# Two normalised graph layers on 64 graphs: the kernel's opening written anew

## The chip, the cores and the metric

The kernel runs on one core of a Trainium2 chip. The metric is the device time of one execution in microseconds. The engines are TensorE (PE in the profile), VectorE (DVE), ScalarE (ACT), GpSimd (POOL) and SyncE (SP), which here only issues loads and stores. All numbers are float32 (fp32); "fp32r" is the rounded form in which split numbers are held.

## The reference

There are 64 graphs of 128 nodes with 128 features. Cut to what matters (one graph h; the batch norms of the convolutions, the biases and the adjacency's layout are left out):

```python
h = maximum(layernorm(x), 0)
c = relu(bn1(conv1(h)))                        # 1 tap, 128 -> 128
x_conv = relu(bn2(conv2(c)) + h)               # 17 taps along the nodes
s = h @ w_se.T + b_se                          # 3 coordinates per node
A = exp(-squared_distance(s)) * adj
x_nmp = A @ relu(h @ w_msg.T + b_msg)
r, z = sigmoid(gates of [x_conv, x_nmp] and of h)
x = x + (1 - z) * tanh(n-gate with r) + z * h
h2 = maximum(layernorm(x), 0)
out = x + adj @ (h2 @ w_l1) + b_l1
```

## The kernel before

The graphs go in 16 groups of four, so most tiles are 128 x 512. Two groups p = 2t and q = 2t + 1 make a pair. The program is an opening and eight steps. In step t the front of groups a = 2t + 2 and b = 2t + 3 runs (turn, conv1, messages, coordinates, distances, neighbour sums), the middle of groups 2t and 2t + 1 (the 17-tap convolution and the gates), and the back of groups 2t - 2 and 2t - 1 (second layer). The opening runs the fronts of groups 0 to 3, prepares the weights and, in this version, ends with the middle of groups 0 and 1.

The order on every engine is written out by hand: each engine has a function `opening()` and a function `step(t)` and executes its list strictly in order. Semaphores connect the engines; `have(eng, s, n)` waits until s has reached n.

Precision: products are split. A float32 matrix is rounded by ScalarE into a "hi" part, and VectorE computes the "lo" part as the residue; a product is three matmuls (L262 to L264): hi by hi, lo by hi, hi by lo. `hidden` (L552) reads a turned group from PSUM twice, into h_hi and hT; `hidden_lo` (L810) makes h_lo. `split_hi`/`split_lo` do it for the field of the convolution (cx_hi, cx_lo), `round_w`/`split_w` for its weights in five parts (conv_hi, conv_lo), and the gates' weights have gate_hi, gate_lo.

The 17-tap convolution works on four phases of the nodes and is rewritten so that nine products (X22, X12, X21, X23, X32, X11, X13, X31, X33, with four or five taps each) suffice. For that, sums of weights are made first (GpSimd, L1103 to L1110) and differences of the conv1 output (GpSimd, `pre`, five passes per pair, written to px and ac). `scaled_first`, `scaled_third`, `between` and GpSimd's `sums` (four passes of 512) combine the products, `conv_out` and `conv_lo_out` finish them.

`normalise1` takes the statistics of a group of x on VectorE, `scale1` on GpSimd raises the variance to the power -0.5 (rs), `shift1` and ScalarE's `first` (four activations for a group) apply it; `apply1` does so on VectorE for groups 0 and 1. `pairs` takes the three coordinates out of PSUM, squares and sums them and writes the pair rows; `rows_turn` on TensorE turns these, `left_rows` and `right_rows` read them, `distances` multiplies them, `decay` is the exponential and `masked` the product with the adjacency. `rows_turn(g)` must be done before `pairs(g + 1)` overwrites the pair rows. `neighbour_sums` writes the bank that `sums_hi` and `sums_lo` read; `gates_h(0)` waits for the second `sums_lo` before its last three matmuls. `gates` on VectorE and ScalarE, with `blend_start` and `blend_end`, compute the recurrent unit.

`keep_clock(n)` issues n matmuls of the identity whose result isn't used. The tensors `h2` are two pieces of `work`, where the convolution's weights lie in the opening; the gates' weights are loaded into the slots of x groups 5 to 7, so those groups are loaded after the gates' weights are split (L244).

Of the kernel before, what the change touches and what calls it, by code (L numbers as in the profile page):

```python
# [4 lines left out]
F32 = mybir.dt.float32  # L5
# [33 lines left out]
def gnn_kernel(nc, x_in, adj_in, vec_in, early_in, conv_in, gate_in, late_in, bias_in, out):  # L39
    ctx = ExitStack()  # L40
    with ctx:
# [68 lines left out]
        sv = sb("sv", [128, GG, S + 1])  # L110
# [39 lines left out]
        wsum_set, w_rounded, w_split = map(sem, ("wsum_set", "w_rounded", "w_split"))  # L150
# [40 lines left out]

        def turn_bank(g):
            return pI if g == 1 else pF
# [17 lines left out]
        W_SUMS = (2, 2, 3, 0, 0)  # L211
# [10 lines left out]
        def _(sp):  # L222
# [18 lines left out]
            load_x(4)  # L241
            for g in range(4, ARING):
                load_adj(g)
# [16 lines left out]
        def _(pe):  # L260
# [79 lines left out]
            def neighbour_sums(g):  # L340
# [7 lines left out]
                for j in range(GG):  # L348
                    last = pe.matmul(graph(rows_bank(g), j), graph(msg[g % 2], j), graph(att[g % 2], j), start=True, stop=True)
# [66 lines left out]
            def opening():  # L416
                pe.wait_ge(ident_set, 1)
                keep_clock(17)
                x_turn(0)
                x_turn(1)  # L420
                keep_clock(9)
                conv1(0)
                conv1(1)
                messages(0)
                pe.wait_ge(w_split, 1)
# [3 lines left out]
                rows_turn(0)  # L429
# [3 lines left out]
                distances(0)  # L433
                rows_turn(1)
                pe.wait_ge(w_split, 3)
                product(pQ, 0, X21, four(M21, True))
                x_turn(2)
                distances(1)
                neighbour_sums(0)
                pe.wait_ge(cxlo_set, 3)  # L440
                product(pQ, 1, X23, four(M23)).then_inc(f_done[1], 1)
                conv1(2)
                messages(2)
                x_turn(3)
                neighbour_sums(1)
                pe.wait_ge(s1_set, 1)
                product(pP, 0, X32, four(M32)).then_inc(f_done[2], 1)
                conv1(3)
                messages(3)
                pe.wait_ge(w_split, 5)  # L450
                pe.wait_ge(cxlo_set, 5)
                pe.wait_ge(t_set, 1)
                product(pQ, 0, X11, four(A0, True))
                rows_turn(2)
                product(pQ, 1, X13, four(A2)).then_inc(f_done[3], 1)
                distances(2)
                pe.wait_ge(s32_set, 1)
                rows_turn(3)
                product(pP, 0, X31, four(A1))
                distances(3)  # L460
                neighbour_sums(2)
                product(pP, 1, X33, four(A3)).then_inc(f_done[4], 1)
                neighbour_sums(3)
                for g in range(2):
                    gates_h(g)
                    gates_n(g)
                    gates_c(g)
# [65 lines left out]
        def _(act):  # L533
# [5 lines left out]
            def round_w(k):  # L539
                have(act, wsum_set, W_SUMS[k])  # L540
                act.activation(conv_hi[:, W_PARTS[k]], conv[:, W_PARTS[k]], ACT.Copy).then_inc(w_rounded, 1)
# [10 lines left out]
            def hidden(g):  # L552
                have(act, hT_placed, g + 1)
                act.activation(half(h_hi, g), turn_bank(g)[:], ACT.Relu).then_inc(hhi_set, 1)
                have(act, zh_set, g - 3)
                act.activation(half(hT, g), turn_bank(g)[:], ACT.Relu).then_inc(hT_set, 1)

# [13 lines left out]
            def messages(g):  # L571
                have(act, s_set, g + 1)
                have(act, nmp_done, g - 1)
                act.activation(msg[g % 2].rearrange("p (g d) -> p g d", g=GG), ms[:, :, 0:D], ACT.Relu)\
                   .then_inc(msg_set, 1)
# [65 lines left out]
            def gates(t):  # L641
# [10 lines left out]
                if t == 0:  # L652
                    first(4)
                    first(5)
# [4 lines left out]
            def opening():  # L659
                act.dma_start(vec[:], vec_in).then_inc(vec_loaded, 16)  # L660
                act.dma_start(late[:], late_in).then_inc(late_loaded, 16)
# [4 lines left out]
                hidden(0)  # L666
                hidden(1)
# [3 lines left out]
                round_w(0)  # L671
                conv1_out(1)
                split_hi(0, 0)
                messages(0)
                round_w(1)
                split_hi(0, 1)
                left_rows(0)
                messages(1)
                round_w(2)
                decay(0)  # L680
                split_hi(0, 2)
                left_rows(1)
                first(2)
                first(3)
                scaled_first(0)
                round_w(3)
                hidden(2)
                decay(1)
                round_w(4)
                sums_hi(0)  # L690
                conv1_out(2)
                hidden(3)
                split_hi(0, 3)
                split_hi(0, 4)
                messages(2)
                sums_hi(1)
                act.wait_ge(gate_loaded, 16)
                act.activation(gate_hi[:], gate, ACT.Copy).then_inc(gate_rounded, 1)
                scaled_third(0)
                conv1_out(3)  # L700
                messages(3)
                left_rows(2)
                decay(2)
                left_rows(3)
                split_hi(1, 0)
                split_hi(1, 1)
                decay(3)
                sums_hi(2)
                split_hi(1, 2)
                sums_hi(3)  # L710
                gates(0)
# [66 lines left out]
        def _(dve):  # L778
# [36 lines left out]

            def pairs(g):
# [119 lines left out]
            def gates(t):  # L936
# [5 lines left out]
                if t == 0:  # L942
                    sums_lo(3)
                if t == 0:
                    normalise1([4, 5])
# [270 lines left out]
```

## Time and the profile before

| | us |
|---|---|
| median of 3 runs | 382.32 (381.64 to 383.23) |
| the profiled execution | 385.51 |
| its span, first to last instruction | 383.4 |
| TensorE busy | 345.2 |
| VectorE busy | 285.2 |
| ScalarE busy | 208.3 |
| GpSimd busy | 175.4 |
| mean granted TensorE clock | 0.942 of full |

The span is what the trace covers; 2.1 us of the execution's time lie outside it. Times in the rows are from the start of the span.

### The profile page before, as it was taken

How to read it: one execution, taken by the hardware profiler on the slowest of the kernel's cores; microseconds unless marked ns; L12 is line 12 of the kernel's file. 1: busy time of each engine (PE TensorE's matmuls, PEld its weight loads, DVE VectorE, ACT ScalarE, POOL GpSimd, SP SyncE). 2: the span in 40 equal slices, each digit the busy share in tenths (PEclk: the TensorE clock that was granted, in tenths of full speed). 3: DMA queues.
4: the chain of work that ended last, by engine and by line, in shares of the span. 5: the costliest groups of instructions: out<-in, count | busy, mean ns of one | idle time of the engine just before them, and what ended most of it. 6: DMA issues, size and time to landing. Idle time of an engine off the chain costs nothing.

```text
span 383.4 us, 6302 instructions
## 1 busy us (share of the span) xinstructions
PE 345.2 (90%) x2196; PEld 314.9 (82%) x2196; DVE 285.2 (74%) x736; ACT 208.3 (54%) x402; POOL 175.4 (46%) x140
## 2 busy tenths in 40 slices
PE   7777956979999899999999999989999999989935
PEld 7776856759998899889987999889988998989725
DVE  3596878778877997698878887798758976743571
ACT  1545823485854586548745785458545835261422
POOL 7762336211890369224952298028901592153031
PEclk9875989998999999999999999999999999999955
DMA  7600020000130013000210031002100010000001
GB/s 257 264 3 0 0 85 0 0 3 0 57 109 2 1 41 122 6 0 30 100 39 1 2 110 56 0 2 68 44 1 2 0 57 0 3 29 27 0 0 56
DMA packets 7807, 15.10 MB, mean 39 GB/s; under 512 B 992, under 2 KB 1376, under 8 KB 7648
## 3 DMA queue, kind: packets, MB, share of 16 engines
q1 hardware_dynamic: 7488, 14.56, 10.9%
q8 instruction: 18, 0.29, 0.3%
q10 hardware_dynamic: 288, 0.14, 0.1%
q14 instruction: 13, 0.11, 0.1%
HBM read 10.50 MB, written 4.19 MB: 38 GB/s over the span
## 4 chain that ended last, share of the span: by engine, by line
issue 45%; POOL 32%; DVE 9%; PE 7%; ACT 5%; DMA 1%; SPq 0%; POOLq 0%; ACTq 0%; DVEq 0%
POOL work L1116 5%; POOL rs L1074 4%; POOL ac L769 3%; POOL base L1126 3%; POOL base L1128 3%; POOL px L773 3%; POOL base L1132 2%; POOL px L771 2%; POOL px L766 2%; POOL rs L1069 2%; DMA x_ring<-x_in 1%; ACT hn L548 1%; POOL px L763 1%; DVE cx_lo L862 1%; DVE st L786 1%
## 5 line engine op out<-in xcount | busy, mean ns | idle before, releaser
L1074 POOL TENSOR_TENSOR rs<-ve,neg_half 128x4 f32<-128x4 f32 x16 | 16.2, 1010 | 98.7 <-DVE ve L903 98.7
L262 PE MATMUL pP<-cx_hi,conv_hi 128*128 128x256 f32 x176 | 54.2, 308 | 4.1 <-DVE cx_lo L862 4.1
L264 PE MATMUL pP<-cx_hi,conv_lo 128*128 128x256 f32 x176 | 52.0, 296 | 0.0
L263 PE MATMUL pP<-cx_lo,conv_hi 128*128 128x256 f32 x176 | 52.0, 295 | 0.0
L262 PE MATMUL pQ<-cx_hi,conv_hi 128*128 128x256 f32 x144 | 46.0, 319 | 4.1 <-issue 3.6
L1069 POOL TENSOR_TENSOR rs<-ve,neg_half 128x8 f32<-128x8 f32 (+1 forms) x9 | 16.4, 1825 | 63.6 <-DVE ve L793 63.6
L263 PE MATMUL pQ<-cx_lo,conv_hi 128*128 128x256 f32 x144 | 43.2, 300 | 0.0
L264 PE MATMUL pQ<-cx_hi,conv_lo 128*128 128x256 f32 x144 | 43.2, 300 | 0.0
L262 PEld LDWEIGHTS pP<-cx_hi,conv_hi 128*128 128x128 f32 x176 | 34.1, 194 | 4.4 <-issue 2.5
L596 ACT ACTIVATE work<-work,nb,rs 128x128 f32<-128x128 f32 x64 | 26.3, 483 | 15.0 <-DVE nb L907 15.0
L862 DVE TENSOR_TENSOR cx_lo<-px,cx_hi 128x576 fp32r<-128x576 f32 x32 | 34.0, 1082 | 0.6 <-ACT cx_hi L537 0.6
L264 PEld LDWEIGHTS pP<-cx_hi,conv_lo 128*128 128x128 f32 x176 | 34.2, 194 | 0.0
L263 PEld LDWEIGHTS pP<-cx_lo,conv_hi 128*128 128x128 f32 x176 | 34.2, 194 | 0.0
L262 PEld LDWEIGHTS pQ<-cx_hi,conv_hi 128*128 128x128 f32 x144 | 28.9, 201 | 4.8 <-issue 3.7
L1116 POOL TENSOR_TENSOR work<-work,late 128x512 f32<-128x512 f32 x16 | 23.1, 1442 | 14.8 <-DVE pair L838 11.2
L263 PEld LDWEIGHTS pQ<-cx_lo,conv_hi 128*128 128x128 f32 x144 | 28.9, 201 | 0.0
L264 PEld LDWEIGHTS pQ<-cx_hi,conv_lo 128*128 128x128 f32 x144 | 28.9, 201 | 0.0
L923 DVE SCALAR_TENSOR_TENSOR xc_lo<-base,xc_hi 128x512 fp32r<-128x512 f32 x16 | 17.1, 1068 | 12.8 <-ACT xc_hi L606 12.8
L616 ACT ACTIVATE work<-pNR,rz_b 128x512 f32<-128x512 f32 x16 | 11.0, 687 | 26.4 <-PE pNR L264 26.4
L853 DVE TENSOR_TENSOR att<-att,adj_ring 128x512 f32<-128x512 f32 x16 | 23.6, 1474 | 1.7 <-ACT att L587 1.3
L548 ACT ACTIVATE hn<-x_ring,nb,rs 128x128 f32<-128x128 f32 x56 | 22.3, 483 | 1.6 <-DVE nb L799 1.6
L537 ACT ACTIVATE cx_hi<-px 128x576 fp32r<-128x576 f32 x32 | 20.8, 676 | 2.3 <-POOL px L763 2.3
(233 smaller groups left out, 1018.0 us busy)
## 6 DMA issues: line engine op xcount, KB each, us to landing
x_ring<-x_in SPq DMA_DIRECT2D x16, 256.0 KB, 2.6
adj_ring<-adj_in SPq DMA_DIRECT2D x16, 256.0 KB, 3.1
out<-x_ring SPq DMA_DIRECT2D x16, 256.0 KB, 2.0
work<-conv_in SPq DMA_DIRECT2D x1, 1088.0 KB, 7.7
x_ring<-gate_in SPq DMA_DIRECT2D x1, 576.0 KB, 8.0
work<-bias_in SPq DMA_DIRECT2D x1, 132.0 KB, 7.6
early<-early_in SPq DMA_DIRECT2D x1, 129.5 KB, 3.2
late<-late_in ACTq DMA_DIRECT2D x1, 128.0 KB, 3.4
```

The costliest lines, as they stand in the source:

```text
L262: pe.matmul(acc, w_hi, m_hi, start=start, stop=False)
L263: pe.matmul(acc, w_hi, m_lo, start=False, stop=False)
L264: return pe.matmul(acc, w_lo, m_hi, start=False, stop=stop)
L537: act.activation(cx_hi[:, CX_PARTS[k][0]:CX_PARTS[k][1]], cx_source(k), ACT.Copy).then_inc(cxhi_set, 1)
L548: last = act.activation(graph(hn[g % 2], j), xs(g, j), ACT.Identity, bias=nb1[:, i:i + 1], scale=rs1[:, i:i + 1])
L596: last = act.activation(graph(h2[g % 2], j), graph(x1[g % 2], j), ACT.Relu, bias=nb2[g % 2][:, j:j + 1], scale=rs2[g % 2][:, j:j + 1])
L853: dve.tensor_tensor(att[g % 2], att[g % 2], adjs(g), ALU.mult).then_inc(att_set, 1)
L862: dve.tensor_tensor(cx_lo[:, part], cx_source(k), cx_hi[:, part].bitcast(F32), ALU.subtract)\
L923: dve.scalar_tensor_tensor(xc_lo[:, 2 * e:2 * e + 2], base[e][:], 0.0, xc_hi[:, 2 * e:2 * e + 2].bitcast(F32), ALU.max, ALU.subtract)\
L1069: pool.tensor_tensor(rs1[:, lane], ve1[:, lane], neg_half[:, lane], ALU.pow).then_inc(rs1_set, 1)
L1074: pool.tensor_tensor(rs2[g % 2][:], ve2[g % 2][:], neg_half[:, 0:GG], ALU.pow).then_inc(rs2_set, 1)
L1116: pool.tensor_tensor(x1[g % 2].rearrange("p (g d) -> p g d", g=GG), x1[g % 2].rearrange("p (g d) -> p g d", g=GG), l1_bias, ALU.add).then_ ...
```

## The change

Only the openings change, and what they call.

- SP: x of group 1 is loaded ahead of `early`; `late` is loaded by SP behind x of group 4 instead of by ScalarE at the start.
- GpSimd: `scale1([0])` and `scale1([1])` are placed among the vector constants; the weight sums don't wait for hn; the third weight sum (of the odd parts) moves to VectorE. The residue of the gates' weights moves from VectorE to GpSimd, behind `sums(0)`.
- TensorE: 15, 3 and 5 clock matmuls instead of 17 and 9, in other places. The nine products come ahead of rows, distances and neighbour sums of groups 0 and 1. The rows, distances and neighbour sums of groups 2 and 3 stand among the gates of groups 0 and 1.
- VectorE: `pairs` is divided into `coordinates` (which frees the PSUM bank) and `pair_rows`; sv has two buffers. The finishing of the convolution and the blend of group 0 are interleaved with the fronts of groups 2 and 3; `normalise1([6, 7])` stays last.
- ScalarE: `hidden` is divided into two functions; `first(4)` and `first(5)` move ahead of the last of the gates. The messages of groups 2 and 3 go to the h2 pieces, when the convolution's weights there have been read.

```diff
             load_x(0)
+            load_x(1)
             sp.dma_start(early[:], early_in).then_inc(early_loaded, 16)
-            load_x(1)
...
             load_x(4)
+            sp.dma_start(late[:], late_in).then_inc(late_loaded, 16)
...
+        def msg_of(g):
+            return (h2 if 1 < g < 4 else msg)[g % 2]
...
-        W_SUMS = (2, 2, 3, 0, 0)
+        W_SUMS = (2, 1, 0, 0, 0)
```

TensorE's opening after the change:

```python
keep_clock(15); x_turn(0); keep_clock(3); x_turn(1)
conv1(0); conv1(1); messages(0); keep_clock(5)
product X22 (w_split 1, cxlo 1); messages(1)
product X12 (w_split 2, cxlo 2)
product X21 (w_split 3); product X23 (cxlo 3)
product X32 (s1_set)
product X11 (w_split 4, cxlo 4, t_set); x_turn(2)
product X13 (w_split 5, cxlo 5)
rows_turn(0); conv1(2)
product X31 (s32_set); messages(2); x_turn(3); product X33
rows_turn(1); conv1(3); distances(0); distances(1)
messages(3); neighbour_sums(0); neighbour_sums(1)
gates_h(0); gates_n(0); gates_c(0)
rows_turn(2); gates_h(1); distances(2); rows_turn(3); gates_n(1)
distances(3); neighbour_sums(2); gates_c(1); neighbour_sums(3)
```

VectorE's opening after the change (one call after another):

```python
normalise1([0]); normalise1([1]); apply1(0); early_lo; apply1(1)
hidden_lo(0); hidden_lo(1); odd weight sum; bias_r
split_lo(0, 0); split_w(0); coordinates(0); split_w(1); split_lo(0, 1)
split_w(2); coordinates(1); split_lo(0, 2); normalise1([2, 3])
split_w(3); split_lo(0, 3); between(0); shift1([2, 3])
split_w(4); split_lo(0, 4); pair_rows(0); hidden_lo(2); pair_rows(1)
hidden_lo(3); right_rows(0); coordinates(2); right_rows(1)
masked(0); masked(1); coordinates(3)
conv_out(0, 0); sums_lo(0); conv_lo_out(0, 0)
conv_out(0, 1); sums_lo(1); conv_lo_out(0, 1)
pair_rows(2); pair_rows(3); right_rows(2); normalise1([4, 5])
blend_start(0); masked(2); right_rows(3); shift1([4, 5])
split_lo(1, 0); split_lo(1, 1); masked(3); blend_end(0); sums_lo(2)
split_lo(1, 2); split_lo(1, 3); sums_lo(3); split_lo(1, 4); normalise1([6, 7])
```

ScalarE's, from the first split of the field:

```python
split_hi(0, 0); round_w(0); round_w(1); messages(0); split_hi(0, 1)
round_w(2); split_hi(0, 2); messages(1); round_w(3); split_hi(0, 3)
scaled_first(0); round_w(4); split_hi(0, 4); gate_hi; first(2)
scaled_third(0); hidden(2); first(3); left_rows(0); conv1_out(2)
hidden(3); left_rows(1); messages(2); conv1_out(3); decay(0); decay(1)
messages(3); conv_round(0, 0); sums_hi(0); conv_round(0, 1); sums_hi(1)
split_hi(1, 0); hidden_gate(0); left_rows(2); reset_gate(0); decay(2)
update_gate(0); left_rows(3); candidate(0); decay(3)
split_hi(1, 1); split_hi(1, 2); sums_hi(2); first(4); split_hi(1, 3)
hidden_gate(1); first(5); reset_gate(1); sums_hi(3); update_gate(1); split_hi(1, 4)
```

GpSimd's, behind the weight sums: `pre(0, 1)` to `pre(0, 5)`, `scale1([2, 3])`, `sums(0)`, gate_lo, `pre(1, 1)` to `pre(1, 3)`, `scale1([4, 5])`, `pre(1, 4)`, `pre(1, 5)`.

## Rows read from the trace of the kernel before

**Rows 1.** The page: busy time, share of the span, instructions.

```profile
PE 345.2 (90%) x2196; PEld 314.9 (82%) x2196; DVE 285.2 (74%) x736; ACT 208.3 (54%) x402; POOL 175.4 (46%) x140
```

**Rows 2.** Stretches: their length, busy time (instructions) of each engine, granted clock, DMA.

```profile
27.00:39.00 12.00, 9.61 (x48) 8.65 (x48) 7.70 (x14) 7.44 (x16) 4.58 (x4) 0.57 0.00 0
...
66.70:80.60 13.90, 13.90 (x57) 10.88 (x56) 10.12 (x32) 7.28 (x14) 2.09 (x1) 0.92 0.00 0
80.60:124.70 44.10, 41.05 (x270) 37.80 (x270) 35.13 (x101) 27.86 (x56) 20.50 (x14) 0.96 0.11 37
124.70:165.70 41.00, 39.82 (x270) 36.56 (x269) 34.19 (x92) 25.49 (x50) 20.98 (x14) 1.00 0.12 40
```

**Rows 3.** TensorE in order of time: start, duration, operation, idle time before, releaser.

```profile
1.51 6.92 PE L283 MATMUL pP<-ident 128*128 128x128 f32 x34 [1.51 <-POOL ident L1055]
...
15.00 0.48 PE L262 MATMUL pH<-h_hi,early_hi 128*128 128x512 f32 x1
...
51.63 0.36 PE L262 MATMUL pQ<-cx_hi,conv_hi 128*128 128x256 f32 x1 [3.57 <-issue]
...
52.18 0.42 PE L262 MATMUL pQ<-cx_hi,conv_hi 128*128 128x256 f32 x1
52.39 0.41 PE L263 MATMUL pQ<-cx_lo,conv_hi 128*128 128x256 f32 x1
...
66.74 0.77 PE L262 MATMUL pNR<-h_hi,gate_hi 128*128 128x512 f32 x1
...
80.59 0.66 PE L293 MATMUL pF<-ident,hn 128*128 128x128 f32 x4
...
86.63 0.76 PE L262 MATMUL pH<-h_hi,early_hi 128*128 128x512 f32 x1 [3.06 <-DVE h_lo L813]
```

**Rows 4.** VectorE, then GpSimd, in order of time, 18 to 32 us.

```profile
18.67 1.28 DVE L862 TENSOR_TENSOR cx_lo<-c,cx_hi 128x288 fp32r<-128x288 f32 x1 [0.32 <-ACT cx_hi L537]
...
25.86 0.76 DVE L862 TENSOR_TENSOR cx_lo<-px,cx_hi 128x576 fp32r<-128x576 f32 x1
...
30.45 0.69 DVE L845 TENSOR_TENSOR right<-pZ,vec 64x512 fp32r<-64x512 f32 x1
...
18.23 1.40 POOL L763 TENSOR_TENSOR px<-c 128x576 f32<-128x576 f32 x1 [0.96 <-ACT c L567]
19.59 1.61 POOL L766 TENSOR_TENSOR px<-c 128x560 f32<-128x560 f32 x1
24.90 2.55 POOL L1069 TENSOR_TENSOR rs<-ve,neg_half 128x8 f32<-128x8 f32 x1 [3.69 <-DVE ve L793]
...
30.27 1.38 POOL L773 TENSOR_TENSOR px<-ac,px 128x560 f32<-128x560 f32 x1
```

**Rows 5.** VectorE, then GpSimd, in order of time, 46 to 48 us.

```profile
46.22 1.14 DVE L827 CAST svx<-sv 128x16 fp32r<-128x16 f32 x1
...
46.04 1.29 POOL L1128 TENSOR_TENSOR base<-base,s 128x512 f32<-128x512 f32 x1
```

**Rows 6.** VectorE, ScalarE and GpSimd in order of time: single durations.

```profile
3.39 0.88 DVE L786 BATCH_NORM_STATS2 st<-x_ring 128x6 f32<-128x128 f32 x4 [3.39 <-DMA x_ring<-x_in]
...
7.19 0.88 DVE L786 BATCH_NORM_STATS2 st<-x_ring 128x6 f32<-128x128 f32 x4 [2.31 <-DMA x_ring<-x_in]
...
22.30 1.64 DVE L786 BATCH_NORM_STATS2 st<-x_ring 128x6 f32<-128x128 f32 x8
...
24.73 1.22 DVE L867 TENSOR_TENSOR conv_lo<-work,conv_hi 128x1024 fp32r<-128x1024 f32 x1
...
17.39 0.77 ACT L567 ACTIVATE c<-pQ,bn_b,bn_a 128x512 f32<-128x512 f32 x1
...
34.16 3.19 ACT L548 ACTIVATE hn<-x_ring,nb,rs 128x128 f32<-128x128 f32 x8 [0.75 <-DVE nb L799]
...
11.01 2.36 POOL L1103 TENSOR_TENSOR work<-work 128x1024 f32<-128x1024 f32 x1 [1.24 <-DVE hn L806]
```

More of the change, by code:

```diff
@@ L432, in opening @@
                 product(pP, 1, X12, four(M12, True)).then_inc(f_done[0], 1)
[L433 to L434 removed]
                 pe.wait_ge(w_split, 3)
                 product(pQ, 0, X21, four(M21, True))
[L437 to L439 removed]
                 pe.wait_ge(cxlo_set, 3)
                 product(pQ, 1, X23, four(M23)).then_inc(f_done[1], 1)
+                pe.wait_ge(s1_set, 1)
+                product(pP, 0, X32, four(M32)).then_inc(f_done[2], 1)
@@ L442, in opening @@
+                pe.wait_ge(w_split, 4)
+                pe.wait_ge(cxlo_set, 4)
+                pe.wait_ge(t_set, 1)
+                product(pQ, 0, X11, four(A0, True))
+                x_turn(2)
+                pe.wait_ge(w_split, 5)
+                pe.wait_ge(cxlo_set, 5)
+                product(pQ, 1, X13, four(A2)).then_inc(f_done[3], 1)
+                rows_turn(0)
                 conv1(2)
+                pe.wait_ge(s32_set, 1)
+                product(pP, 0, X31, four(A1))
                 messages(2)
@@ L444, in opening @@
                 x_turn(3)
-                neighbour_sums(1)
[L446 to L453, printed above, removed]
+                product(pP, 1, X33, four(A3)).then_inc(f_done[4], 1)
+                rows_turn(1)
+                conv1(3)
@@ L454, in opening @@
+                distances(0)
+                distances(1)
+                messages(3)
+                neighbour_sums(0)
+                neighbour_sums(1)
+                gates_h(0)
+                gates_n(0)
+                gates_c(0)
                 rows_turn(2)
-                product(pQ, 1, X13, four(A2)).then_inc(f_done[3], 1)
+                gates_h(1)
                 distances(2)
-                pe.wait_ge(s32_set, 1)
                 rows_turn(3)
-                product(pP, 0, X31, four(A1))
+                gates_n(1)
@@ L460, in opening @@
                 distances(3)
                 neighbour_sums(2)
-                product(pP, 1, X33, four(A3)).then_inc(f_done[4], 1)
+                gates_c(1)
                 neighbour_sums(3)
[L464 to L467, printed above, removed]
             def step(t):
@@ L670, in opening @@
                 conv1_out(0)
-                round_w(0)
+                hidden_full(1)
                 conv1_out(1)
                 split_hi(0, 0)
+                round_w(0)
+                round_w(1)
                 messages(0)
-                round_w(1)
                 split_hi(0, 1)
-                left_rows(0)
[L678 to L690, printed above, removed]
+                round_w(2)
+                split_hi(0, 2)
+                messages(1)
+                round_w(3)
+                split_hi(0, 3)
+                scaled_first(0)
+                round_w(4)
+                split_hi(0, 4)
+                act.wait_ge(gate_loaded, 16)
+                act.activation(gate_hi[:], gate, ACT.Copy).then_inc(gate_rounded, 1)
@@ L691, in opening @@
+                first(2)
+                scaled_third(0)
+                hidden(2)
+                first(3)
+                left_rows(0)
                 conv1_out(2)
                 hidden(3)
-                split_hi(0, 3)
-                split_hi(0, 4)
+                left_rows(1)
                 messages(2)
-                sums_hi(1)
-                act.wait_ge(gate_loaded, 16)
-                act.activation(gate_hi[:], gate, ACT.Copy).then_inc(gate_rounded, 1)
-                scaled_third(0)
@@ L700, in opening @@
-                conv1_out(3)
-                messages(3)
+                conv1_out(3)
+                decay(0)
+                decay(1)
+                messages(3)
+                conv_round(0, 0)
+                sums_hi(0)
+                conv_round(0, 1)
+                sums_hi(1)
+                split_hi(1, 0)
+                hidden_gate(0)
                 left_rows(2)
+                reset_gate(0)
                 decay(2)
+                update_gate(0)
                 left_rows(3)
-                split_hi(1, 0)
+                candidate(0)
@@ L706, in opening @@
+                decay(3)
                 split_hi(1, 1)
-                decay(3)
+                split_hi(1, 2)
                 sums_hi(2)
-                split_hi(1, 2)
+                first(4)
+                split_hi(1, 3)
+                hidden_gate(1)
+                first(5)
+                reset_gate(1)
                 sums_hi(3)
-                gates(0)
+                update_gate(1)
+                split_hi(1, 4)
             def step(t):
```

141 lines of the change are left out of this document (79 added, 62 removed).

## The prediction

> **What bounds the kernel now.** I read the page's busy times first [rows 1]: TensorE is busy 90% of the span and no other engine is close. Then the table by stretches [rows 2]. From step 1 on TensorE is busy nearly all the time (39.8 of 41.0 us in step 2), so from there on the kernel can only shift. In the opening it is not: the mean granted clock from 27 to 39 us is 0.57, near the lower of its two levels (1.2 of 2.4 GHz), and VectorE and GpSimd carry the load. Then TensorE in order of time [rows 3]: product X11 starts at 51.63 behind 3.57 of idle time, the gates at 66.74, step 1 turns group 4 at 80.59 and stands still 3.06 us before conv1(4) at 86.63, released by VectorE's hidden_lo(4). What TensorE does from conv1(4) on is unchanged by the edit. So the time moves by what conv1(4) moves, and I follow the new orders to it.
>
> **Who holds whom.** cx_lo at 18.67, 288 wide, takes 1.28 us; it ends at 19.95, just after GpSimd's px of 18.23 ends at 19.63. The next px, begun at 19.59, takes 1.61 instead of 1.40 [rows 4]. A CAST of 16 elements takes 1.14 and ends at 47.36, with GpSimd's sum (46.04 + 1.29) [rows 5]. So a VectorE operation with two SBUF inputs, or a copy within SBUF, waits out a whole GpSimd pass, the next pass waits for it, and they alternate. VectorE reading PSUM (right, 0.69 in the middle of a pass) isn't held [rows 4]. The one exception that I see is the power for rs: a cx_lo ran beside it in 0.76, while that rs (2.55) had waited for the residue before [rows 4, 6].
>
> The Trainium skill, SBUF — State Buffer, section "Who interferes with whom", gives the same lock for every GpSimd instruction that reads SBUF, with no exception for rs. By it split_lo(0,3) would wait out an rs of about 1.6 us after the third norm, and the sum below would end some 1.3 us later, near 388.5. The cx_lo of 0.76 beside an rs shows the contrary, so it isn't in the sum.
>
> **The change, part by part.** All times are on the profile's clock; durations are start to start, some 0.1 less than what the rows list, from [rows 3 to 6]: a 1024-wide residue 1.13, a 640-wide 0.74, a 576-wide 0.67, 512 wide 0.61 to 0.69, statistics of two groups 2.5 (1.64 of them the first part), a px pass 1.4, a sum of 512 1.3, a sum of 1024 2.36, eight ScalarE norms 3.2, other operations of 512 columns 0.5 to 0.7 on either engine.
>
> *Loads and first norms.* x(1) is loaded second instead of third and late leaves the front. Before, group 1's statistics began at 7.19 [rows 6]. Bounds for the new start: 4.4 (1 us behind x(0) at 3.39) and 7.2; I take 5.0. rs(0) moves ahead of five vector constants (about 1.2 us), so hn(0) is there when the 15 clock matmuls (of 17 in 6.92 us) end, near 7.7, and hn(1) near 9. conv1(0) before stood behind nine clock matmuls, until 15.00; now it starts near 10.2. The second c1 half is written at 14.9 instead of 18.16 (17.39 plus 0.77). The five clock matmuls behind messages(0) end near 17.8, ahead of the first product's operands: free.
>
> *Weight sums on two engines.* GpSimd's third sum goes to VectorE (1.15) and GpSimd need not wait for hn. Both read SBUF, so they don't overlap; it saves 2.58 of GpSimd and costs VectorE 1.2. From 13.15 (conv1(0) at 10.2, its two readers and both hidden_lo, 0.6 to 0.9 each), VectorE has to do, up to the last cx_lo of the field: odd sum 1.15, bias 0.35, five weight residues 0.74 + 4 x 1.13, five field residues 0.36 + 4 x 0.67, norms 2.5, between 0.67, small ones 0.3: 13.3 us. Held by GpSimd: rest of a sum 0.3, five px 7.0, two of the four sums 2.6: 9.9. So the last field residue is at 36.4, and the first seven products run from 18.8 to 38.2; X11, the sixth, starts near 32 instead of 51.63. Up to here the new order is far ahead.
>
> *The pair rows behind the residues.* rows_turn(0) on TensorE now waits for pair_rows(0), which three GpSimd passes hold: two sums 2 x 1.3, and the gate residue, moved to GpSimd: 1152 wide, 2.36 x 1152/1024 = 2.66. With 0.65 of copies: 42.5. Queued behind rows_turn(0) are conv1(2) and X31, so TensorE stands from 38.2 to 42.5 and continues at the lower clock (after the idle time before 51.63 it fell likewise: 0.21 from one matmul of 256 columns to the next). hidden_lo(2) 0.65, conv1(2) 1.0, X31 12 x 0.21 = 2.5, messages(2) 0.9, turn 0.5, both reads 1.2: hT(3) at about 49.5.
>
> *To the gates.* hidden_lo(3) 0.7, conv1(3) 0.9, distances(0) 0.3, left_rows(1) 0.3, messages(2) 0.5, conv1_out(3) 0.7: 53.0. This last releases GpSimd's px for step 1, against which masked(0) and masked(1) alternate: 2 x (1.4 + 0.6), then coordinates(3): 57.1. From there a chain between VectorE and ScalarE that nothing else covers: conv_out, xc_hi, n_hi, n_lo, conv_lo, conv_out, xc_hi, n_hi, n_lo, nine at 0.5 to 0.7: 5.7, so n_lo(1) at 62.8. gates_h(0) has done six of nine matmuls by 59.4 and stands on it.
>
> *Fronts among the gates.* Rest of gates 0: 21 more matmuls of 512 columns, 4.9, and 1.3 for the clock that fell again (the 57 matmuls of the old gates' stretch took 13.9 [rows 2], or 0.24 each, but the first, behind an idle time, shows 0.77); rows_turn(2) at 69.2. pair_rows(3) waited for it, and behind it on VectorE stand its copies 0.65, right 0.65, statistics(4, 5) 2.5, blend_start(0) 2.0, masked(2) 0.65, right(3) 0.65: 76.4. distances(3) ends 76.8; TensorE had gates_h(1) and gates_n(1) (4.2) as cover for 7. Behind distances(3) on ScalarE: decay 0.6, two splits 1.15, sums_hi 0.6, first(4) 1.6, split 0.6, hidden_gate 0.6, first(5) 1.6, reset 0.6, sums_hi 0.6, update 0.6, split 0.6: 85.9. Then VectorE, in order: residue 0.65, statistics(6, 7) 2.5, blend_start(1) 2.0, hidden_lo(4) 0.65. conv1(4) near 91.5, against 86.63: **4.9 us later**. In plain sums: from the start of the gates to conv1(4) it was 19.9 us; now it is 28.7 from n_lo(1), because 10 us of VectorE work for groups 2 and 3 was moved behind that point.
>
> Moving first(4) and first(5) up (3.2 of ScalarE) and late to SP cost nothing by themselves: x_turn(4) has hn(4) at about 80.7, and late isn't read before step 1.
>
> *Sum.* Profiled execution: span 383.4 + 4.9 = 388.3, with the 2.1 outside it 390.4. That execution (385.51) is 3.2 above the median of 382.32, so the median comes to 387.2; I give **387.0**. Bounds: x(1) from 4.4 to 7.2 moves the sum by -0.3 to +1; the gate residue from nothing held to fully held, -2.7 to 0; two falls of the clock, each 0 to 1.5, so -2.8 to +1; the ends of the long chains about 2 either way. The likeliest case's own range is 383.5 to 391.
>
> **The rivals.**
> *Faster: the passes overlap.* If VectorE's residues in the first stretch weren't held by GpSimd (9.9 us from 15 to 36), everything behind is that much earlier: 387.2 - 9.9 = 377.3. It decides from 4.9 us of the waits saved. For it: the residues might start just ahead of a px pass, and the order of start decides. Against: [rows 4, 5] at every meeting. Chance 0.22, in which I count the milder savings from 7 us on.
> *No change: only the middle is shorter.* If pair_rows(0) slips in ahead of the gate residue and the clock stays up, 2.7 + 1.3 + 1 go: about 382. For it: the order of two queues at one moment decides. Against: two sums hold VectorE there first [rows 5]. Chance 0.17.
> *Slower still: the clock.* After each of four idle times of 3 to 6 us the matmuls run at half rate for as long as they did after 51.63, also in step 1, and conv1(4) starts a further 4 us late: 391. For it: 0.57 from 27 to 39 [rows 2]. Against: much of that time TensorE isn't what is waited for. Chance 0.08.
> *My forecast.* 0.53.
>
> **How the numbers follow.** Half a per cent, 1.9 us, is about what a measurement of this kernel can tell from no change: below 380.4 faster, above 384.2 slower. Faster 0.22, same 0.17, slower 0.61. The range leaves out about 0.12 below and 0.08 above: 378.5 to 391.5.
>
> **What the profile after would show.** Right: x statistics of group 1 near 5; c1's second half near 15; residues of 1.8 to 2.5 us alternating with px passes; last cx_lo of the field near 36; TensorE idle some 4 us before rows_turn(0), 3 us within gates_h(0), and 5 us or more before conv1(4) near 91; steps 2 to 7 at 41.0. **What would make it wrong.** The forecast fails if n_lo(1) comes before 58 (then conv1(4) is no later than it was), if residues keep their 1.13 beside px, or if ScalarE reaches hidden(4) before 81.

## The result and the profile after

| | before | after |
|---|---|---|
| median of 4 runs, us | 382.77 (381.64 to 385.43) | 388.67 (387.91 to 390.74) |
| profiled execution, us | 385.51 | 387.91 |
| its span, us | 383.4 | 386.0 |
| mean granted clock | 0.942 | 0.949 |

The ratio is 1.0137, with a 95% interval of 1.010 to 1.0174: slower by 5.2 us on the median of before (the medians of the four runs each lie 5.9 apart). The forecast was 387.0 in a range of 378.5 to 391.5, with 0.61 on slower.

The execution of before that the rows of the prediction come from was 2.7 us above that median. A second profile of the unchanged kernel (383.01 us, span 380.5) is what I compare with below. Two of the experiments, eight clock matmuls at both places and the earlier statistics, were profiled in a disturbed execution, so nothing is read from their traces. Three of the stops of TensorE in that second trace, the last one at conv1(4), in order of time (start, duration, operation, idle time before, releaser). Then its stretches from 14.2 us to the gates, on to conv1(4), step 1, and the end of the program from a turn of the second layer on (length, busy time and number of instructions of PE, PEld, DVE, ACT, POOL, granted clock, DMA):

```profile
18.56 0.55 PE L262 MATMUL pP<-cx_hi,conv_hi 128*128 128x256 f32 x1 [3.17 <-DVE cx_lo L862]
25.23 0.36 PE L262 MATMUL pP<-cx_hi,conv_hi 128*128 128x256 f32 x1 [2.05 <-DVE cx_lo L862]
...
84.55 0.47 PE L262 MATMUL pH<-h_hi,early_hi 128*128 128x512 f32 x1 [3.06 <-DVE h_lo L813]
...
14.20:64.76 50.56, 34.14 (x215) 31.70 (x214) 40.98 (x87) 25.45 (x47) 24.68 (x16) 0.86 0.09 29
64.76:84.55 19.79, 15.98 (x80) 12.69 (x79) 15.64 (x53) 12.05 (x23) 3.72 (x2) 1.00 0.01 1
84.55:125.54 40.99, 39.81 (x269) 36.56 (x269) 34.16 (x91) 25.48 (x50) 20.95 (x14) 1.00 0.13 40
...
359.97:380.50 20.53, 9.64 (x41) 8.12 (x39) 9.59 (x29) 5.90 (x12) 4.53 (x4) 0.57 0.07 26
```

The same stretches after the change, with the one from the turn of rows 0 to conv1(3), and one of 41 us as in [rows 2]:

```profile
14.20:57.76 43.56, 33.82 (x206) 30.69 (x205) 33.56 (x60) 21.70 (x39) 25.70 (x14) 0.83 0.11 37
57.76:90.24 32.48, 23.01 (x100) 17.78 (x99) 24.62 (x80) 15.80 (x32) 7.38 (x4) 0.87 0.00 1
90.24:132.31 42.07, 41.23 (x269) 38.03 (x269) 33.71 (x91) 25.37 (x50) 20.91 (x14) 0.96 0.12 39
...
41.00:49.45 8.45, 8.07 (x43) 7.24 (x43) 2.37 (x12) 2.14 (x4) 0.00 (x0) 0.70 0.29 95
...
127.00:168.00 41.00, 39.87 (x270) 36.62 (x269) 34.15 (x92) 25.48 (x50) 20.95 (x14) 1.00 0.12 40
...
366.69:386.00 19.31, 8.47 (x41) 7.15 (x39) 9.59 (x29) 5.90 (x12) 4.53 (x4) 0.68 0.07 27
```

The gates start 7.0 us earlier (57.76 against 64.76), but from there to conv1(4) it takes 32.5 us instead of 19.8, 12.7 more. Together conv1(4) is 5.7 us later (90.24 against 84.55). VectorE is busy for 58.2 us from 14.2 to conv1(4), against 56.6, and idle for 17.9, against 13.7: what was won before the gates is in part work that was moved behind them, and most of the 5.7 is new idle time of VectorE.

The span is 5.5 longer, but it isn't the same shift carried through. Step 1 takes 42.07 us instead of 40.99, behind the stop before conv1(4) and at a clock of 0.96 instead of 1.00. The later steps take 41.0 as before [rows 2]. The end takes 19.31 instead of 20.53, with the same 41 matmul records at a clock of 0.68 instead of 0.57. So 5.7 + 1.1 - 1.2 make the 5.5, and that conv1(4) and the span agree is partly chance.

VectorE of the changed kernel, from its first residue to the copies that release `rows_turn(0)`; these answer to [rows 4, 5]:

```profile
15.55 1.30 DVE L897 TENSOR_TENSOR cx_lo<-c,cx_hi 128x288 fp32r<-128x288 f32 x1 [0.76 <-ACT cx_hi L546]
16.77 2.00 DVE L902 TENSOR_TENSOR conv_lo<-work,conv_hi 128x640 fp32r<-128x640 f32 x1
...
18.77 2.36 DVE L902 TENSOR_TENSOR conv_lo<-work,conv_hi 128x1024 fp32r<-128x1024 f32 x1
21.06 1.96 DVE L897 TENSOR_TENSOR cx_lo<-px,cx_hi 128x576 fp32r<-128x576 f32 x1
22.94 2.41 DVE L902 TENSOR_TENSOR conv_lo<-work,conv_hi 128x1024 fp32r<-128x1024 f32 x1
...
25.35 0.74 DVE L897 TENSOR_TENSOR cx_lo<-px,cx_hi 128x576 fp32r<-128x576 f32 x1
...
29.57 0.75 DVE L897 TENSOR_TENSOR cx_lo<-px,cx_hi 128x576 fp32r<-128x576 f32 x1
...
33.51 1.82 DVE L897 TENSOR_TENSOR cx_lo<-px,cx_hi 128x576 fp32r<-128x576 f32 x1
35.26 1.24 DVE L858 TENSOR_TENSOR sq<-sv 128x12 f32<-128x12 f32 x1
...
36.73 1.13 DVE L862 CAST svx<-sv 128x16 fp32r<-128x16 f32 x1
37.89 2.53 DVE L864 TENSOR_TENSOR svx<-sv,svx 128x16 fp32r<-128x16 f32 x1
...
40.80 0.17 DVE L873 COPY pair<-svx 128x8 f32<-128x8 f32 x1
```

GpSimd over the same time:

```profile
18.05 2.01 POOL L798 TENSOR_TENSOR ac<-c 128x576 f32<-128x576 f32 x1
20.13 2.27 POOL L800 TENSOR_TENSOR px<-ac,px 128x576 f32<-128x576 f32 x1
22.36 1.90 POOL L802 TENSOR_TENSOR px<-ac,px 128x560 f32<-128x560 f32 x1
28.61 2.57 POOL L1115 TENSOR_TENSOR rs<-ve,neg_half 128x8 f32<-128x8 f32 x1 [4.35 <-DVE ve L822]
...
36.55 1.28 POOL L1177 TENSOR_TENSOR base<-base,s 128x512 f32<-128x512 f32 x1
37.78 2.61 POOL L1188 TENSOR_TENSOR gate_lo<-x_ring,gate_hi 128x1152 fp32r<-128x1152 f32 x1
```

Read the two in turn: 1.96 for a residue that takes 0.74 alone at 25.35, and a pass that takes 2.27 instead of 1.4. At 37.89 an operation on 16 elements takes 2.53, because gate_lo has just begun at 37.78; both end within 0.03 us of each other. TensorE's main stops from there to conv1(4), and conv1(3):

```profile
41.02 0.48 PE L333 MATMUL pZ<-ident,pair 128*128 128x128 f32 x1 [2.90 <-DVE pair L873]
49.45 0.50 PE L266 MATMUL pH<-h_hi,early_hi 128*128 128x512 f32 x1 [0.25 <-DVE h_lo L842]
...
62.00 0.50 PE L266 MATMUL pZ<-h_hi,gate_hi 128*128 128x512 f32 x1 [1.73 <-DVE n_lo L892]
...
80.05 1.95 PE L353 MATMUL pF<-att,work 128*128 128x128 f32 x8 [2.00 <-DVE n_lo L892]
83.50 1.09 PE L297 MATMUL pF<-ident,hn 128*128 128x128 f32 x4 [1.50 <-DVE n_lo L892]
90.24 0.62 PE L266 MATMUL pH<-h_hi,early_hi 128*128 128x512 f32 x1 [2.22 <-DVE h_lo L842]
```

After the stop before 41.02 the granted clock is 0.70 up to conv1(3).

### The profile page after: what moved, and what is told of

It reads as the page before. It is cut to its first block, busy times and chain, and to the rows that moved or that the text cites. A ratio compares the mean times of both kernels' runs of the same rounds, so it can differ in the third digit from the quotient of the medians.

```text
span 386.0 us, 6290 instructions
## 1 busy us (share of the span) xinstructions
PE 344.5 (89%) x2190; PEld 311.4 (81%) x2190; DVE 287.7 (75%) x736; ACT 208.1 (54%) x402; POOL 179.5 (46%) x140
## 4 chain that ended last, share of the span: by engine, by line
issue 43%; POOL 32%; DVE 12%; PE 7%; ACT 5%; DMA 1%; POOLq 0%; ACTq 0%; DVEq 0%
POOL work L1158 5%; POOL rs L1120 4%; POOL ac L798 3%; POOL base L1168 3%; POOL base L1170 3%; POOL px L802 3%; POOL rs L1115 3%; POOL base L1174 2%; POOL px L800 2%; POOL px L795 2%; DVE conv_lo L902 2%; DVE st L815 1%; POOL px L792 1%; DVE cx_lo L897 1%; DVE h_lo L842 1%
## 5 line engine op out<-in xcount | busy, mean ns | idle before, releaser
L1120 POOL TENSOR_TENSOR rs<-ve,neg_half 128x4 f32<-128x4 f32 x16 | 16.1, 1009 | 97.9 <-DVE ve L938 97.9
L266 PE MATMUL pQ<-cx_hi,conv_hi 128*128 128x256 f32 x144 | 44.9, 312 | 1.2 <-DVE cx_lo L897 0.6
L267 PE MATMUL pQ<-cx_lo,conv_hi 128*128 128x256 f32 x144 | 42.5, 295 | 0.0
L897 DVE TENSOR_TENSOR cx_lo<-px,cx_hi 128x576 fp32r<-128x576 f32 x32 | 35.4, 1123 | 1.3 <-ACT cx_hi L546 1.3
L266 PEld LDWEIGHTS pQ<-cx_hi,conv_hi 128*128 128x128 f32 x144 | 28.0, 195 | 1.9 <-issue 1.5
L267 PEld LDWEIGHTS pQ<-cx_lo,conv_hi 128*128 128x128 f32 x144 | 28.0, 195 | 0.0
L268 PEld LDWEIGHTS pQ<-cx_hi,conv_lo 128*128 128x128 f32 x144 | 28.0, 194 | 0.0
```

The costliest lines, as they stand in the source:

```text
L266: pe.matmul(acc, w_hi, m_hi, start=start, stop=False)
L267: pe.matmul(acc, w_hi, m_lo, start=False, stop=False)
L268: return pe.matmul(acc, w_lo, m_hi, start=False, stop=stop)
L897: dve.tensor_tensor(cx_lo[:, part], cx_source(k), cx_hi[:, part].bitcast(F32), ALU.subtract)\
L1120: pool.tensor_tensor(rs2[g % 2][:], ve2[g % 2][:], neg_half[:, 0:GG], ALU.pow).then_inc(rs2_set, 1)
```

## The experiments

Four theories stood against each other. *The place of the fronts*: the loss comes from the fronts of groups 2 and 3 standing among the gates. *The statistics*: it comes from those of groups 4 to 7, which VectorE makes behind the start of the gates. *The gate residue*: on GpSimd it holds the pair rows, and with them TensorE. *The clock*: it falls after TensorE's stop, and that costs. Against the first there is also *the sum*: VectorE's busy time up to hidden_lo(4), which contains its waits for GpSimd, sets conv1(4), whichever order its parts stand in. Every ratio is to the kernel before, of runs taken beside each other, with a 95% interval.

### The first part of the change alone: 0.998

The kernel before with x(1) early, the first norms early, the odd weight sum on VectorE (`W_SUMS = (2, 1, 0, 0, 0)`), 15, 3 and 5 clock matmuls, and `late` on SP. VectorE and ScalarE have the new order up to the first two residues, and everything behind is in the old order.

> The kernel before with only the first part of the change: loads, scale1, weight sums on two engines, clock matmuls, the order up to split_lo(0,1); rows, products and gates in the old order. Theory A: the first part is worth little, since before's second trace has conv1(0) at 12.31 already and X22 at 18.56 against 18.82: 382.5 (381.5 to 383.5). Rival C (the first part itself does harm, by the port waits from 15 to 24 us): 385 or more.

Measured: 0.9982 [0.9958, 1.0007], 382.73 us in 12 runs. conv1(0) starts at 10.18 us instead of 12.31, but the gates start at 65.06 (64.76 before) and conv1(4) at 84.96 (84.55). The two microseconds won at the start are gone by the first product, X22, which starts at 19.53 instead of 18.56: VectorE stands 2.50 us for ScalarE's hT before hidden_lo(1) and 1.45 for cx_hi before the first residue, and has the odd weight sum to do (1.21). The first part is neither gain nor loss.

### The gate residue held back: 1.0038

One line on GpSimd, ahead of gate_lo:

```diff
+                pool.wait_ge(pair_set, 2)
                 pool.tensor_tensor(gate_lo[:], gate, gate_hi[:].bitcast(F32), ALU.subtract).then_inc(gate_split, 1)
```

> The changed kernel, but GpSimd makes the residue of the gates' weights only when pair_rows(1) is done. Theory A and B: pair_rows(0) ends 2.4 us earlier and with it rows_turn(0), conv1(2), coordinates(3) and conv1(4); time 386.3 (385.5 to 387.5). Rival (TensorE's order has slack there): conv1(4) moves by under 0.7 us and the time by nothing that can be told, 388.7.

Measured: 1.0038 [1.0018, 1.0058], 383.95 us in 12 runs. VectorE of this kernel, where the 2.53 was:

```profile
36.73 1.11 DVE L862 CAST svx<-sv 128x16 fp32r<-128x16 f32 x1
37.88 0.17 DVE L864 TENSOR_TENSOR svx<-sv,svx 128x16 fp32r<-128x16 f32 x1
...
38.42 0.17 DVE L873 COPY pair<-svx 128x8 f32<-128x8 f32 x1
```

and the TensorE stop that follows, and the one before z of the gates:

```profile
38.65 0.33 PE L333 MATMUL pZ<-ident,pair 128*128 128x128 f32 x1 [1.41 <-DVE pair L873]
...
57.77 0.50 PE L266 MATMUL pZ<-h_hi,gate_hi 128*128 128x512 f32 x1 [1.73 <-DVE n_lo L892]
```

The pair rows are there 2.38 us earlier (38.59 against 40.97). From conv1(2) to conv1(3) it now takes 5.98 us (39.24 to 45.22) instead of 7.84 (41.61 to 49.45). Together conv1(3) is 4.23 us earlier, and conv1(4) 4.35 (85.89). This one wait gives back 1.0 of the 1.4 per cent, more than the expectation had for it (385.5 to 387.5 us). The gate residue, where it stood, is shown to be the larger part of the loss.

### Eight clock matmuls ahead of the turn: 1.0131

```diff
+                pe.wait_ge(s32_set, 1)
+                keep_clock(8)
                 rows_turn(0)
                 conv1(2)
-                pe.wait_ge(s32_set, 1)
```

> The changed kernel with eight clock matmuls ahead of rows_turn(0), in TensorE's idle time of 2.9 us. If the lower clock behind that idle time costs what the rows suggest, conv1(2) to x_turn(3) takes 4.3 instead of 5.9 us and conv1(4) comes 1.6 us earlier: 387.1 (386.3 to 387.8). If it costs nothing that is waited for: 388.7, or up to 0.5 more when the clock matmuls end after the pair rows.

Measured: 1.0131 [1.0108, 1.0155], 387.95 us. From conv1(2) at 42.19 to conv1(3) at 48.16 it takes 5.97 us, as if nothing had stood still, so n_lo(1) ends 1.3 us earlier (60.65). But conv1(4) starts at 90.34, where it was. The gain is lost between z of the gates and the turn of rows 2. The stretch from z to the end of the pair rows' copies, this kernel and the one with the gate residue held back:

```profile
60.71:68.09 7.38, 7.38 (x25) 5.58 (x25) 2.75 (x19) 0.71 (x3) 0.00 (x0) 0.78 0.00 0
```

```profile
57.77:63.65 5.88, 5.88 (x25) 4.48 (x25) 2.74 (x19) 0.70 (x3) 0.00 (x0) 1.00 0.00 0
```

The same 25 matmul records at 0.78 and at 1.00 of the clock. In this kernel z had waited 3.31 us, in the other 1.73. The lower clock has only changed places: in the changed kernel it was ahead of z, where the six matmuls of gates_h(0) took 2.5 us (57.76 to 60.27) and TensorE had to wait for n_lo anyway; here they took 1.6 (55.77 to 57.40), and the lower clock stands behind z, where nothing covers it.

### Clock matmuls at both places: 1.0126

As above, and in `gates_h(0)`, between its sixth matmul and the wait for n_lo:

```diff
+                    pe.wait_ge(ct_set, 1)
+                    for _ in range(8):
+                        pe.matmul(pQ[:, 0:N], ident[:], ident[:], start=True, stop=True)
                     have(pe, nlo_set, 2)
```

> e3_clock, with eight more clock matmuls in gates_h(0) where it waits 3.3 us for n_lo(1). In e3_clock the 1.3 us gained up to n_lo(1) were gone again at rows_turn(2) (6.7 us after it instead of 5.0). If the clock took them, they stay now: conv1(4) 1.3 to 1.8 us earlier, 386.5. If something else took them: 388.

Measured: 1.0126 [1.0092, 1.0161], 388.12 us, read from the times alone. The second set of clock matmuls gives nothing that can be told from the first alone, or from the changed kernel (1.0137). The clock as a cause by itself isn't borne out: whatever it costs, these matmuls didn't bring it back. That they filled the stop before z, and what the clock then was, isn't shown.

### The statistics of groups 4 to 7 earlier: 1.0068

```diff
                 pair_rows(1)
+                normalise1([4, 5])
                 hidden_lo(3)
...
                 pair_rows(2)
+                shift1([4, 5])
+                normalise1([6, 7])
                 pair_rows(3)
```

(and both taken out of their old places)

> The changed kernel, but the statistics of groups 4 and 5 stand in VectorE's idle time behind pair_rows(1), and those of 6 and 7 in that ahead of pair_rows(3). Theory A (what was moved behind the start of the gates loads VectorE up to hidden_lo(4)): distances(3) 2.5 us earlier, conv1(4) 4 to 5 us earlier, near 85.5; time 384 (383 to 385.5). Theory B (the loss is in the port waits and cold clock before the gates, the rest follows): less than 1.5 us gained, time 387 to 388.5.

Measured: 1.0068 [1.0045, 1.0091], 385.48 us. It halves the loss. In the changed kernel VectorE stands 5.91 us ahead of hidden_lo(3):

```profile
48.71 0.69 DVE L842 SCALAR_TENSOR_TENSOR h_lo<-pF,h_hi 128x512 fp32r<-128x512 f32 x1 [5.91 <-ACT hT L568]
```

and the statistics of groups 4 and 5 (2.5 us) can run there. This result too is read from the times alone, so that they ran in that stop is only argued.

### Both, and one variant: the gains don't add

With the wait for the pair rows and the early statistics together:

> The edits of e1_norms and e2_gate_wait together. If both gains add: 388.7 - 3.2 - 4.7 = 380.8 (380 to 382), faster than before. If TensorE's or ScalarE's chain takes over at conv1(4): 382 to 383.5.

Measured: 1.0088 [1.0054, 1.0122], 387.8 us: worse than the wait alone (1.0038) and no better than the early statistics alone (1.0068), where both branches of the expectation had 383.5 or less. Where it went, VectorE and TensorE of this kernel:

```profile
46.84 1.64 DVE L815 BATCH_NORM_STATS2 st<-x_ring 128x6 f32<-128x128 f32 x8 [5.44 <-DMA x_ring<-x_in]
...
50.01 0.79 PE L266 MATMUL pH<-h_hi,early_hi 128*128 128x512 f32 x1 [4.05 <-DVE h_lo L842]
```

x of group 5 is loaded only when the gates' weights have been split, since they lie in its slot. The wait put the split later, the statistics stood on the load, and hidden_lo(3) behind them, and TensorE stood 4.05 us before conv1(3). The one edit held back the load that the other one needed.

The same with GpSimd's first pass of step 1 behind masked(0) and masked(1):

> As e6_norms_gate, and GpSimd makes the px of step 1 only when masked(1) is done. masked(0) and masked(1) took 3.24 us beside the px passes instead of 1.3; coordinates(3) and all behind it come 1.9 us earlier: 1.5 to 2.5 us under e6_norms_gate. If the px then holds conv_lo_out and pair_rows instead: under 0.7 us gained or some lost.

Measured: 1.006 [1.0037, 1.0084], 386.63 us. coordinates(3) ends 1.4 us sooner, but the passes then meet conv_lo_out (1.59 us instead of 0.68), and n_lo(1) ends at 62.84 instead of 63.28. The two intervals overlap, so that this is better than the kernel without the edit isn't shown.

### The fronts of 2 and 3 ahead of the gates: 1.0163

TensorE's order (the other engines follow it):

```diff
                 neighbour_sums(0)
+                rows_turn(2)
                 neighbour_sums(1)
-                gates_h(0)
-                gates_n(0)
-                gates_c(0)
-                rows_turn(2)
-                gates_h(1)
                 distances(2)
                 rows_turn(3)
-                gates_n(1)
                 distances(3)
                 neighbour_sums(2)
-                gates_c(1)
                 neighbour_sums(3)
+                for g in range(2):
+                    gates_h(g)
+                    gates_n(g)
+                    gates_c(g)
```

> The changed kernel, but rows, distances and neighbour sums of groups 2 and 3 ahead of the gates again, on all engines; the nine products stay first. Theory A: the gates start later, near 66, but conv1(4) follows about 20 us after, near 86: 384.5 (383 to 386). Theory D (only the sum of VectorE's work and port waits counts, not where the fronts stand): 388 to 389.

Measured: 1.0163 [1.0132, 1.0194], 390.59 us, above both branches of the expectation (the profiled execution, 388.68, was the fastest of six). TensorE of this kernel stands where nothing of the gates covers:

```profile
61.09 0.48 PE L333 MATMUL pF<-ident,pair 128*128 128x128 f32 x1 [4.48 <-DVE pair L871]
66.25 0.48 PE L333 MATMUL pF<-ident,pair 128*128 128x128 f32 x1 [2.07 <-DVE pair L871]
...
91.78 0.47 PE L266 MATMUL pH<-h_hi,early_hi 128*128 128x512 f32 x1 [1.66 <-DVE h_lo L840]
```

With the fronts ahead, the gates start at 73.95 and conv1(4) at 91.78, later than with the fronts among the gates. But this edit moved more than the place. The first of these stops waits for the pair rows of group 2, and they now stand beside GpSimd's passes for step 1:

```profile
55.32 1.34 DVE L856 TENSOR_TENSOR sq<-sv 128x12 f32<-128x12 f32 x1
...
56.90 1.12 DVE L860 CAST svx<-sv 128x16 fp32r<-128x16 f32 x1
...
58.26 1.27 DVE L867 COPY pair<-svx 128x48 f32<-128x48 f32 x1
59.45 1.43 DVE L869 TENSOR_SCALAR pair<-svx 128x24 f32<-128x24 f32 x2
```

In the changed kernel the same four take 0.16, 0.17, 0.19 and 0.25 us (from 62.46 on), so 4.4 us of this chain are new waits for GpSimd, and VectorE is busy for 61.5 us up to conv1(4), against 58.2. Taking the fronts out of the gates was not a gain as a whole; whether their place by itself costs anything, this run doesn't show.

### A mended order: 1.0031, and two more

The wait for the pair rows; normalise1([4, 5]) ahead of pair_rows(3); update_gate(0) ahead of decay(2); masked(3) and sums_lo(2) ahead of split_lo(1, 1) and blend_end(0), and on ScalarE sums_hi(2) ahead of split_hi(1, 2); first(5) in step 1; normalise1([6, 7]) ahead of sums_lo(3).

> e2_gate_wait, with the statistics of groups 4 and 5 in VectorE's idle time ahead of pair_rows(3) (not where they wait for x of group 5), update_gate(0) ahead of decay(2), masked(3) and sums_lo(2) ahead of blend_end(0), the statistics of 6 and 7 in the wait for the last n_hi, and first(5) in step 1. If the last stretch is what I think, conv1(4) comes 4 to 6 us earlier than the 85.89 of e2_gate_wait: 379.5 (378 to 381), clearly under before. If a wait of TensorE or ScalarE takes over again, as in e6_norms_gate: 382.5 to 384.

Measured: 1.0031 [1.0002, 1.006], 384.24 us in 12 runs, slightly above both branches of the expectation. The profiled execution was the fastest of the twelve (381.24), 3.0 below their median, so its times are early ones. In it conv1(4) starts at 84.00, but TensorE now stands elsewhere, behind 2.5 us of statistics:

```profile
79.11 1.09 PE L297 MATMUL pF<-ident,hn 128*128 128x128 f32 x4 [5.01 <-DVE n_lo L893]
```

So one more run puts normalise1([6, 7]) behind the last split again:

> The version with the gate residue held back and the norms of 4 and 5 ahead, but with the statistics of groups 6 and 7 behind sums_lo(3) and the last splits again, as in the changed kernel. In the version before this one TensorE stood 5.01 us before x_turn(4) on an n_lo that ended at 78.96 behind 2.5 us of those statistics. Theory 'VectorE's summed work up to hidden_lo(4) sets conv1(4)': the statistics still stand ahead of hidden_lo(4), so n_lo(3) ends near 76.4 and x_turn(4) starts near 76.6 after 2.5 us of idle time, but conv1(4) stays within 0.7 of 84.0 with idle time in front of it instead, and the time is 383.9 to 384.6, ratio 1.002 to 1.004. Rival 'TensorE's stop before x_turn(4) sets it': conv1(4) comes 1.5 to 2.5 us earlier, 81.5 to 82.5, the time is 381.5 to 382.5 and the ratio is 0.996 to 0.999.

Measured: 1.0037 [1.0014, 1.006], 384.38 us in 12 runs. The stop before x_turn(4) shrinks from 5.01 to 2.98 us and one of 2.36 appears before conv1(4). From distances(3) to conv1(4) it takes 14.00 us (73.38 to 87.38) against 14.23 (69.77 to 84.00). The stop before x_turn(4) wasn't the loss: the time is as expected for that case (383.9 to 384.6). But the expectation's conv1(4) within 0.7 of 84.0 is missed by far. The two kernels have the same instructions up to distances(3), and this trace is there already 3.6 us late. From the turn of rows 0 to conv1(3) they show this (mended order, then this run):

```profile
39.49:46.08 6.59, 6.09 (x43) 5.50 (x43) 2.35 (x12) 2.14 (x4) 2.65 (x1) 1.00 0.14 40
```

```profile
39.34:47.51 8.17, 7.80 (x43) 6.98 (x43) 2.35 (x12) 2.14 (x4) 2.65 (x1) 0.73 0.22 67
```

The clock was granted differently to one and the same work; in this run it had fallen already in X13, ahead of the stop (its matmuls go from 0.30 to 0.41 us at 37.0, in the other trace they stay at 0.30). A further 1.5 us are lost from z to the turn of rows 2 (5.0 and 6.6 us), behind stops of 1.73 and 3.32. So a single trace may be 1.6 us off in one such stretch and 3.6 in the opening, and a difference of that size has to be read from the timed runs.

The last of these runs has the gate residue held back and GpSimd's passes 4 and 5 held until the third weight residue:

```diff
-                for k in range(1, 6):
+                for k in range(1, 4):
                     pre(pool, 0, k)
+                pool.wait_ge(w_split, 3)
+                for k in range(4, 6):
+                    pre(pool, 0, k)
```

> e2_gate_wait, with GpSimd's fourth and fifth px behind the third weight residue. Five residues wait for a px pass each in the changed kernel (7.5 us more than their size); now two of them don't: the third weight residue ends 2.5 us earlier and the last cx_lo of the field 1.2 to 2.5 us earlier, all behind it with it: 382.2 (381.3 to 383). If the wait only moves to the residues behind: 384.

Measured: 1.0035 [1.0006, 1.0064], 383.71 us. (The 7.5 us of the expectation for the five waits are 5.6 by the rows, as added up below.) The last field residue ends at 33.87 instead of 35.33 and n_lo(1) at 56.23 (57.71 with the first wait alone), but from z, after 3.32 us of idle time, to the copies it takes 7.48 us at a clock of 0.77, and conv1(4) is at 86.00, as with the first wait alone (85.89). That place doesn't tell all: conv1(6) starts 0.9 us earlier than with the first wait alone (126.97 against 127.90), since step 1 runs at the full clock, and from there to the end it takes 1.0 us more (254.9 against 253.9). The two spans are the same (381.9 and 381.8).

No version was faster than the kernel before.

## Why the prediction was right, by its own steps

| | forecast | after | second trace of before |
|---|---|---|---|
| second half of c1 written | 14.9 | 15.04 | |
| last field residue ends | 36.4 | 35.33 | |
| pair rows of group 0 | 42.5 | 40.97 | |
| hT(3) | 49.5 | 48.67 | |
| coordinates(3) end | 57.1 | 56.28 | |
| n_lo(1) ends | 62.8 | 61.94 | |
| distances(3) end | 76.8 | 75.02 | |
| conv1(4) starts | 91.5 | 90.24 | 84.55 |
| n_lo(1) to conv1(4) | 28.7 | 28.3 | |

**Sign and mechanism held.** The residues alternate with the passes, as [rows 4, 5] had let expect: the first five wait 0.85 + 1.18 + 1.14 + 1.21 + 1.19 = 5.6 us (their durations less 0.45, 0.82, 1.22, 0.75 and 1.22, which such tiles take alone), and nb and the last residue 1.08 + 1.07 beside the sums: 7.7 us against the 9.9 of the forecast, which is why the chain ran 1 to 2 us ahead of it. The faster rival needed at least 4.9 us of waits saved; 2.2 were. A residue beside rs wasn't held (29.57, 0.75, with rs from 28.61 to 31.18), so the choice of the row over the rule of the Trainium skill (SBUF — State Buffer, "Who interferes with whom") was right here: this trace doesn't agree with that rule for rs, and the 1.3 us that it would have added did not come.

**The gate residue was the largest term.** The forecast had 2.66 for it fully held, with a bound of nothing held, and 0 to 1.5 for a fall of the clock. Taken away it gave 4.35 us at conv1(4), of which 4.23 were there at conv1(3): 2.4 from the pair rows and 1.9 from the stretch behind them. That run is the case of the no-change rival: with the gate residue out of the way and the clock up, about 382; measured 383.95, so 2 us of its sum didn't come. What decided against the rival was the order of two queues, as it had said: GpSimd began gate_lo 0.11 us before VectorE's operation.

**Where TensorE stands** was forecast as 4 us, 3 us and over 5 us; it is 2.90, 1.73 and, in three pieces ahead of conv1(4), 2.00 + 1.50 + 2.22 = 5.7.

**The reason that isn't shown.** "Because 10 us of VectorE work for groups 2 and 3 was moved behind that point": the 28.7 us were right (28.3), and VectorE is in fact busy for 9.0 us more from the start of the gates to conv1(4). But it had 7.4 less to do ahead of them, and with the fronts ahead of the gates again the kernel was no faster (1.0163), with 4.4 us of new waits in that run. That the place costs is neither shown nor excluded. The sum, which was set against it, doesn't fit either. From 14.2 us to conv1(4), one trace each:

| | VectorE busy | idle | conv1(4) |
|---|---|---|---|
| second trace of before | 56.6 | 13.7 | 84.55 |
| first part alone | 56.4 | 14.4 | 84.96 |
| changed kernel | 58.2 | 17.9 | 90.24 |
| gate residue held back | 56.2 | 15.5 | 85.89 |
| the same, passes 4 and 5 later | 54.3 | 17.5 | 86.00 |
| fronts ahead | 61.5 | 16.1 | 91.78 |
| mended order | 57.8 | 12.0 | 84.00 |
| the same, statistics last | 57.1 | 16.1 | 87.38 |

With 2.3 us less to do than in the kernel before, VectorE was done 1.5 later; with 1.2 more (in a trace that ran early), 0.6 earlier. The timed runs agree: the four orders with the gate residue held back differ by 3.5 us in VectorE's work (54.3 to 57.8), but by only 0.7 in their medians (383.71 to 384.38). The rest is idle time of VectorE, and which wait sets it isn't one and the same in these orders.

**The size, and luck in it.** The forecast was 1.7 us below the median. It compared conv1(4) with the 86.63 of [rows 3] and found 4.9 us. In the second trace it stands at 84.55, so the real shift is 5.7; the forecast's own 91.5 was 1.3 too late. The two errors partly cancel. The longer step 1 and the shorter end of the program weren't in the forecast and cancel too (+1.1 and -1.2). The clock of 0.57 from 27 to 39 us [rows 2], on which the slower rival leaned, is 0.86 in the second trace of the same kernel. The early lead had the same flaw: conv1(0) at 15.00 [rows 3] is 12.31 in the second trace, so the new order won 2.2 us there, not 4.8, and the run of the first part alone shows that even this reaches nothing.

**What stays open.** After the wait is in, 0.3 to 0.4 per cent remain in four different orders (1.0038, 1.0031, 1.0037, 1.0035). More work for VectorE isn't the reason: in the first of these it is busy 0.4 us less up to conv1(4) than in the kernel before, and idle 1.8 longer. In three kernels gains before z came back as 1.5 us at a lower clock behind it, after idle times of 3.3 us before z. The traces show where the clock was low but not why it fell there, and clock matmuls brought no time.

## What to carry to other kernels

Moving an operation to an idle engine isn't free when it makes operations of the old engine wait: ask not only what it costs there, but which tiny operation stands across from it at that moment, and what is queued behind that one. Here an operation on 16 elements took 2.5 us, TensorE waited behind it, and its clock was lower in the stretch that followed: 1 per cent of the kernel from an operation that takes 2.6 us on an engine with half its time free. For an engine that works on many small pieces under a deadline, add up both its work and its idle time up to the deadline. Moving a piece into a stop that is there anyway can pay (1.0068 instead of 1.0137), if what the piece needs has arrived (1.0088 when it hadn't); removing one stop alone may only make another (1.0031 and 1.0037).

Take a second profile of the unchanged kernel before reading lead times of 2 us from one, and follow a shift to the end of the program: here 1 us more in step 1 and 1 us less at the end hid each other.

## What the runs showed of the hardware

- Two engines that once collided kept alternating: each of five residues in a row waited 0.85 to 1.21 us for a GpSimd pass, and the passes grew from 1.42 us to between 1.59 and 2.27. The row of collisions ended when GpSimd's last pass was done (24.26); the next residue took 0.74.
- The same instructions took 6.59 us at clock 1.00 in one trace and 8.17 at 0.73 in another. The stop ahead of them was 1.42 us in the first and only 0.83 in the second: there the clock had fallen before the stop. At the end of the program the same 41 matmul records spanned 19.31 us at 0.68 and 20.53 at 0.57.
- Two edits that each gave time alone (1.0038 and 1.0068) gave no more together (1.0088): the first kept a slot occupied into which x had to be loaded for the second, and VectorE waited 5.44 us for that load.
- A lower clock cost nothing where TensorE had to wait anyway (six matmuls in 2.5 instead of 1.6 us, ahead of n_lo) and 1.5 us where it was what the others waited for (25 matmul records in 7.38 instead of 5.88).
